# Three tiles through W1 chunk by chunk, earlier W2 loads, the weight sum over more tiles, seven late buffers

### What does this kernel compute?

```python
xn = layernorm(x)                                   # x: (4, 8192, 1024)
# attention-like branch
h = xn @ W1 + b1                                    # 1024 -> 2048
a, g = split(h, 2)
u = a * sigmoid(g)
u = depthwise_conv(u, softmax(conv_shared_weight))  # 15 taps, 16 heads
attn = u @ W2 + b2                                  # 1024 -> 1024
# feed-forward branch
def act_quant(x):
    scale = 127 / clip(max(abs(x), -1), 1e-5)
    return clip(round(x * scale), -128, 127) / scale
def weight_quant(w):
    scale = 1 / clip(mean(abs(w)), 1e-5)
    return clip(round(w * scale), -1, 1) / scale
f = act_quant(xn) @ weight_quant(w1).T              # 1024 -> 4096
f = silu(conv3(f) + conv_b)                         # 3 taps, per channel
f = act_quant(f) @ weight_quant(w2).T               # 4096 -> 1024
out = x + attn + f
```

### Which lines change?

The two column halves of W1 are worked chunk by chunk over tiles 0, 1 and 2, in place of tile by tile; the 16 casts are shared out anew; tiles 1 to 3 have buffers of their own for the normed rows, and tile 3 one for its transpose. Store and read of Tz are issued by ScalarE, between the casts, and not by SyncE. Five loads of W2 stand ahead of the first stores of n. The background loads 0 to 3 are issued inside tile 3. The sum runs over tiles 4 to 17 (SUM_AT 19, QU_FROM 20), with 3 to 5 units a tile, and the ternary units follow with 4 in the first tile and 5 in each of the 12 others. From load 33 of the second pass on, the slots are given by a list with seven buffers. The scale sum is formed after the first half of W1 of tile 19, in the bank of the transposes, so the convolution of that tile is no longer held back.

```diff
-SUM_AT = 17
-QU_FROM = 18
+LATE_SLOTS = (1, 2, 5, 3, 6, 7, 0, 1, 2, 3, 7, 0, 1, 2, 3, 0)
+SUM_AT = 19
+QU_FROM = 20
...
-    return r % 4 if r >= 33 else r % RING
+    return LATE_SLOTS[r - 33] if r >= 33 else r % RING
...
-    return 5 if p in (21, 25, 29, 31) else 4
+    return 4 if p == QU_FROM else 5
 
 
 def mu_step(p):
-    return {4: 4, 15: 5}.get(p, 5 + p % 2)
+    return {4: 3, 5: 4, 9: 4, 13: 4, 17: 4}.get(p, 5)
+
+
+V_CASTS = ((0, 0), (0, 6), (1, 7))
+A_CASTS = ((0, 1), (0, 3), (0, 5), (0, 7), (1, 1), (1, 3), (1, 5))
+P_CASTS = ((0, 2), (0, 4), (1, 0), (1, 2), (1, 4), (1, 6))
...
+    xT3 = q2[:].bitcast(BF16)[:, 0:D]
+    W2f = W2s[:].bitcast(F32)
...
     def xnT_of(p):
+        if p == 3:
+            return xT3
         return xT2 if p == 2 else xnT[:, (p % 2) * D:(p % 2 + 1) * D]
+
+    def xn_of(p):
+
+        return W2f[:, (p - 1) * D:p * D] if 1 <= p <= 3 else xn[:]
...
     def w2_load(e, kc):
-        if kc % 2 == 0:
-            e.wait_ge(v_w1, kc // 2 + 1)
-        else:
-            e.wait_ge(a_w1, kc // 2 + 1)
+        cast_wait(e, 0, kc)
         e.dma_start(out=land[kc], in_=W2_h[kc * 128:(kc + 1) * 128, :]).then_inc(d_w2[kc], 16)
 
     def sp(e):
         sp_x(e, 0)
         sp_x(e, 1)
-        w1_load(e, 0, 0)
         sp_x(e, 2)
-        for kc in range(2, KC, 2):
+        for kc in range(0, KC, 2):
             w1_load(e, 0, kc)
-        for kc in range(KC - 2):
+        e.wait_ge(p_set, 4)
+        e.dma_start(out=scr_n[120:128, :], in_=zrow[0:8, :]).then_inc(d_z, 16)
+        for kc in range(4):
             w1_load(e, 1, kc)
         sp_x(e, 3)
-        for kc in range(KC - 2, KC):
+        for kc in range(4, KC):
             w1_load(e, 1, kc)
-        e.wait_ge(v_f, 1)
-        e.dma_start(out=scr_T.rearrange("(t c) -> t c", t=128), in_=Zs).then_inc(d_t1, 16)
         sp_x(e, 4)
-        e.wait_ge(p_set, 4)
-        e.dma_start(out=scr_n[120:128, :], in_=zrow[0:8, :]).then_inc(d_z, 16)
+        w2_load(e, 0)
+        w2_load(e, 1)
+        sp_x(e, 5)
+        for kc in range(2, 5):
+            w2_load(e, kc)
         sp_n(e, 0)
         sp_n(e, 1)
-        sp_x(e, 5)
-        for kc in range(4):
+        for kc in range(5, KC):
             w2_load(e, kc)
+        sp_x(e, 6)
         sp_n(e, 2)
-        sp_x(e, 6)
-        e.wait_ge(d_t1, 16)
-        e.dma_start(out=Tz[:, 0:NH * TW - 1],
-                    in_=scr_T[0:128 * (NH * TW - 1)].rearrange("(t c) -> t c", t=128)).then_inc(d_t2, 16)
-        for kc in range(4, KC):
-            w2_load(e, kc)
...
+        if kc == 0:
+            e.wait_ge(v_n, 4)
         e.tensor_copy(W2s[:, kc * D:(kc + 1) * D], land[kc]).then_inc(p_w2, 1)
...
-        pool_w1(e, 0)
-        pool_w1(e, 2)
-        pool_w1(e, 4)
-        pool_w1(e, 6)
+        for n in range(5):
+            pool_w1(e, n)
         pool_rstd(e, 3)
         pool_xb(e, 3)
+        pool_w1(e, 5)
         e.dma_start(out=b2b[:], in_=b2b_h[:]).then_inc(d_cw, 16)
         e.dma_start(out=cwc[:], in_=cw_h[:]).then_inc(d_cw, 16)
         e.dma_start(out=cbc[:], in_=cb_h[:]).then_inc(d_cw, 16)
         pool_rstd(e, 4)
         pool_xb(e, 4)
+        for kc in range(2):
+            pool_w2(e, kc)
         pool_rstd(e, 5)
-        for kc in range(4):
+        pool_xb(e, 5)
+        for kc in range(2, KC):
             pool_w2(e, kc)
-        for p in range(3, NT):
-            if p + 2 < NT and p < 5:
-                pool_xb(e, p + 2)
-            if p == 3:
-                for kc in range(4, KC):
-                    pool_w2(e, kc)
+        pool_rstd(e, 6)
+        pool_xb(e, 6)
+        pool_rstd(e, 7)
+        for p in range(5, NT):
             if p == QU_FROM:
                 for _, u in clip_units(p):
                     pool_clip(e, u)
             if p + 3 < NT:
...
+    def pe_w1_chunk(e, p, s, kc):
+
+        g, a = w1_banks(p, s)
+        if kc == 0:
+            e.wait_ge(a_xT, p + 1)
+            if s == 1:
+                e.wait_ge(v_gl[0], p + 1)
+        if p == 0:
+            cast_wait(e, s, kc)
+        lhs = xnT_of(p)[:, kc * 128:(kc + 1) * 128]
+        w = W1s[:, kc * E2:(kc + 1) * E2]
+        e.matmul(g[:, 0:512], lhs, w[:, D + 512 * s:D + 512 * s + 512], start=(kc == 0), stop=False,
+                 skip_group_check=True)
+        e.matmul(a[:, 0:512], lhs, w[:, 512 * s:512 * s + 512], start=(kc == 0), stop=False,
+                 skip_group_check=True)
+        if kc == KC - 1:
+            pe_bias_half(e, p, s)
...
     def pe(e):
         e.wait_ge(d_id, 16)
         pe_tx(e, 0)
-        pe_w1(e, 0, 0, range(0, 5))
         pe_tx(e, 1)
-        pe_w1(e, 0, 0, range(5, KC))
-        pe_bias_half(e, 0, 0)
-        pe_w1(e, 1, 0, range(0, 4))
+        pe_w1_chunk(e, 0, 0, 0)
+        pe_w1_chunk(e, 1, 0, 0)
         pe_tx(e, 2)
-        pe_w1(e, 1, 0, range(4, KC))
-        pe_bias_half(e, 1, 0)
-        pe_w1(e, 2, 0, range(0, KC))
-        pe_bias_half(e, 2, 0)
-        pe_w1(e, 0, 1, range(0, KC))
-        pe_bias_half(e, 0, 1)
-        pe_w1(e, 1, 1, range(0, KC))
-        pe_bias_half(e, 1, 1)
-        pe_tx(e, 3)
-        pe_w1(e, 2, 1, range(0, KC))
-        pe_bias_half(e, 2, 1)
+        pe_w1_chunk(e, 2, 0, 0)
+        for kc in range(1, KC):
+            for p in range(3):
+                pe_w1_chunk(e, p, 0, kc)
+        for kc in range(KC):
+            for p in range(3):
+                pe_w1_chunk(e, p, 1, kc)
+            if kc == KC - 3:
+                pe_tx(e, 3)
         for p in range(3, NT):
-            nx = p + 1 < NT
             if p % 2 == 1 and p >= 5:
                 pe_w2(e, p - 4)
-            if nx:
+            if p > 3 and p + 1 < NT:
                 pe_tx(e, p + 1)
-            if is_conv(p) and p != SUM_AT:
+            if is_conv(p):
                 pe_conv(e, p, 0)
+            pe_w1(e, p, 0, range(0, KC))
+            pe_bias(e, p)
+            if p == 3:
+                pe_tx(e, 4)
             if p == SUM_AT:
                 e.wait_ge(v_sp, 1)
-                e.wait_ge(a_cT, 4 * ((SUM_AT - 3) // 2))
+                e.wait_ge(a_xT, SUM_AT + 2)
                 for k3 in range(3):
-                    i = e.matmul(bC[:, 0:2], onesb[:], rsp[:, 2 * k3:2 * k3 + 2], start=(k3 == 0), stop=(k3 == 2))
+                    i = e.matmul(bTf[:, 0:2], onesb[:], rsp[:, 2 * k3:2 * k3 + 2], start=(k3 == 0), stop=(k3 == 2))
                 i.then_inc(t_sc, 1)
-            pe_w1(e, p, 0, range(0, KC))
-            pe_bias(e, p)
-            if p == SUM_AT:
-                e.wait_ge(v_qs, 1)
-                pe_conv(e, p, 0)
...
-            e.wait_ge(p_w1, KC // 2)
-            e.wait_ge(a_w1, KC)
+            for kc in range(4, KC):
+                cast_wait(e, 1, kc)
...
     def act_xT(e, p):
         e.wait_ge(t_x, p + 1)
-        if p >= 3:
+        if p == 3:
+            cast_wait(e, 1, 0)
+        elif p > 3:
             e.wait_ge(t_w[1], p - 1)
...
     def act(e):
         e.dma_start(out=idb[:], in_=idb_h[:]).then_inc(d_id, 16)
+        e.dma_start(out=fex, in_=csw_h[:]).then_inc(d_c, 16)
+        w1_load(e, 0, 1)
+        w1_load(e, 0, 3)
         e.dma_start(out=rt[:, 512:1026], in_=b1_h[:]).then_inc(d_b1, 16)
-        e.dma_start(out=fex, in_=csw_h[:]).then_inc(d_c, 16)
-        for kc in range(1, KC, 2):
-            w1_load(e, 0, kc)
+        w1_load(e, 0, 5)
+        w1_load(e, 0, 7)
+        act_xT(e, 0)
         e.wait_ge(v_fs, 1)
         e.activation(fex, fex, Act.Exp).then_inc(a_exp, 1)
-        act_w1(e, 0, (1,))
-        act_xT(e, 0)
-        act_w1(e, 0, (3, 5))
         act_xT(e, 1)
-        act_w1(e, 0, (7,))
+        e.wait_ge(d_id, 16)
+        e.activation(sg[:, 0:1], idb[:, 0:1], Act.Sigmoid)
+        act_w1(e, 0)
+        act_w1(e, 1)
+        e.wait_ge(v_f, 1)
+        e.dma_start(out=scr_T.rearrange("(t c) -> t c", t=128), in_=Zs).then_inc(d_t1, 16)
         act_xT(e, 2)
+        act_w1(e, 2)
+        act_w1(e, 3)
         act_sig(e, 0, 0)
+        e.wait_ge(d_t1, 16)
+        e.dma_start(out=Tz[:, 0:NH * TW - 1],
+                    in_=scr_T[0:128 * (NH * TW - 1)].rearrange("(t c) -> t c", t=128)).then_inc(d_t2, 16)
+        act_w1(e, 4)
         act_sig(e, 1, 0)
-        act_w1(e, 1, (1, 3))
         act_sig(e, 2, 0)
-        act_w1(e, 1, (5, 7))
+        act_w1(e, 5)
+        act_w1(e, 6)
+        act_xT(e, 3)
         act_sig(e, 0, 1)
         act_sig(e, 1, 1)
-        act_xT(e, 3)
-        e.wait_ge(d_t1, 16)
+        act_sig(e, 2, 1)
+        act_cv(e, 3, 0)
+        act_sig(e, 3, 0)
+        act_xT(e, 4)
+        act_cv(e, 3, 1)
+        act_cv(e, 3, 2)
         e.wait_ge(d_z, 16)
         for n in range(4):
             bg_load(e, n)
-        for p in range(3, 34):
+        for p in range(4, 34):
...
-        if p:
-            e.wait_ge(v_n, p)
-        e.tensor_scalar(xn[:], xs(p), lnc[:, c + 12:c + 13], lnc[:, c + 15:c + 16],
+        if p >= 4:
+            e.wait_ge(v_n, p if p > 4 else 1)
```

(121 more changed lines are left out.)

6 lines of the change are left out of this document (removed).

### What did one profiled run look like?

The page is one execution under the profiler, slowest core; times in us unless marked ns, Lnnn a source line. Parts: engine busy times, 40 slices in busy tenths (PEclk is TensorE's granted clock), DMA queues, the critical chain, the costliest instruction groups (busy, mean ns, idle before and its releaser), DMA issues.

```text
span 1392.5 us, 28416 instructions; the slowest of 8 cores (1379.7 to 1392.5 us)
## 1 busy us (share of the span) xinstructions
PE 1320.3 (95%) x9183; PEld 803.4 (58%) x9183; DVE 1021.3 (73%) x1929; ACT 772.5 (55%) x1151; POOL 499.0 (36%) x313
## 2 busy tenths in 40 slices
PE   3599998999999979999999999999999999999998
PEld 1244444444444656666666666666666666666653
DVE  6545654766763687878888788888887888888874
ACT  2337666356666675555555555555555555555540
POOL 3321111354654014424333343243342533334335
PEclk9889999999999999999999999999999999999999
DMA  9978999438987202322242132321431223213223
GB/s 270 303 260 277 323 321 299 143 107 278 278 249 249 76 17 40 76 54 63 50 104 63 47 67 72 77 63 47 93 75 49 63 57 97 63 46 73 71 56 91
DMA packets 86128, 177.82 MB, mean 128 GB/s; under 512 B 40888, under 2 KB 41032, under 8 KB 85984
## 3 DMA queue, kind: packets, MB, share of 16 engines
q1 hardware_dynamic: 63376, 96.88, 22.0%
q10 hardware_dynamic: 17792, 61.77, 14.6%
q0 software_dynamic: 4816, 17.37, 8.0%
HBM read 124.28 MB, written 42.81 MB: 120 GB/s over the span
## 4 chain that ended last, share of the span: by engine, by line
PE 84%; DMA 8%; SPq 2%; issue 2%; ACT 2%; DVE 1%; ACTq 0%; POOL 0%; DVEq 0%; POOLq 0%
PE bk L648 31%; PE bk L666 15%; PE bk L668 8%; PE bT L668 8%; PE bk L571 6%; PE bk L573 6%; PE bk L631 3%; PE bk L632 3%; DMA q<-fw1t 3%; DMA q<-fw2t 2%; DMA Tz<-scr_T 2%; PE bC L613 2%; SPq L347 2%; DMA scr_T<-stg 1%; PE bT L544 1%
## 5 line engine op out<-in xcount | busy, mean ns | idle before, releaser
L648 PE MATMUL bk<-nTw,q 128*128 128x258 bf16 x4096 | 496.3, 273 | 11.2 <-DVE y L1094 10.7
L830 ACT ACTIVATE tapA<-bk,cb_c,cw_c 128x256 f32<-128x256 f32 x512 | 287.5, 562 | 362.6 <-PE bk L648 345.2
L648 PEld LDWEIGHTS bk<-nTw,q 128*128 128x128 fp8e4 x4096 | 398.9, 98 | 112.4 <-issue 19.3
L666 PE MATMUL bk<-q,n2T 128*128 128x512 fp8e4 x1024 | 388.1, 379 | 1.7 <-DVE n2T L1144 1.6
L1087 DVE SCALAR_TENSOR_TENSOR tapA<-bk,cw_c,tapA 128x256 f32<-128x256 f32 x512 | 241.0, 479 | 150.1 <-ACT tapA L830 148.3
L532 POOL TENSOR_TENSOR qt<-h2a,s2b 128x1024 f32<-128x1024 f32 x64 | 157.2, 2462 | 332.0 <-DVE n2T L1144 180.4
L532 POOL TENSOR_TENSOR qt<-h2b,s2b 128x1024 f32<-128x1024 f32 x64 | 158.3, 2484 | 254.7 <-DVE n2T L1144 160.3
L1094 DVE SCALAR_TENSOR_TENSOR y<-bk,cw_c,tapA 128x256 f32<-128x256 f32 x512 | 221.8, 473 | 0.3
L571 PE MATMUL bk<-W1s,xnT 128*128 128x512 bf16 x512 | 198.6, 388 | 7.2 <-DVE W1s L984 5.4
L573 PE MATMUL bk<-W1s,xnT 128*128 128x512 bf16 x512 | 198.1, 387 | 0.0
L668 PE MATMUL bk<-q,n2T 128*128 128x512 fp8e4 x512 | 194.0, 379 | 0.0
(11 more groups left out here) (106 smaller groups left out, 1324.9 us busy)
## 6 DMA issues: line engine op xcount, KB each, us to landing
stg<-fw2t ACTq DMA_DIRECT2D x40, 512.0 KB, 10.7
xr<-xin SPq DMA_DIRECT2D x33, 512.0 KB, 12.9
scr_r<-rt SPq DMA_DIRECT2D x32, 512.0 KB, 7.3
ro<-scr_r SPq DMA_DIRECT2D x32, 512.0 KB, 3.6
ro<-xin POOLq DMA_DIRECT2D x32, 512.0 KB, 6.0
out<-ro SPq DMA_DIRECT2D x32, 512.0 KB, 2.8
q<-fw1t ACTq DMA_DIRECT2D x31, 512.0 KB, 12.6
q<-fw2t ACTq DMA_DIRECT2D x24, 512.0 KB, 14.9
```

What stands on the lines that cost most here:

```text
L648: i = e.matmul(bank[:, 0:258], q1[:, kc * HID + hc * 128:kc * HID + (hc + 1) * 128], nTw[:, o:o + 258], start=(kc == 0), stop=(kc == KC - 1))
L666: e.matmul(b0[:, 0:512], lhs, q2[:, hc * D:hc * D + 512], start=(hc == 0), stop=(hc == HC - 1))
L830: e.activation(tapA[:, (k % 4) * WIN:(k % 4 + 1) * WIN], bank[:, 1:1 + WIN], Act.Identity, bias=cbc[:, hc:hc + 1], scale=cwc[:, hc * 3 + 1 ...
```

### How fast was the old version?

| what | value |
|---|---|
| time, median of 3 runs (lowest) | 1393.63 us (1392.19) |
| profiled execution, its own time | 1394.03 us |
| its span (core 7, the slowest) | 1392.5 us |
| spans of the 8 cores | 1379.7 to 1392.5 us |
| TensorE busy | 1320.3 us (95%) |
| VectorE, ScalarE, GpSimd busy | 1021.3, 772.5, 499.0 us |
| HBM read, written | 124.28 MB, 42.81 MB |

### What happened to the run time?

Slower: a run takes 0.67% more time than it did.

The changed kernel takes 1403.15 us (median of 12 runs), the kernel before 1393.28 us in the same session: ratio 1.0067, 95% interval 1.0053 to 1.008. It is 0.7% slower. The forecast was 1372 us, range 1361 to 1383. In some executions the cores of a die run at a lower granted clock and the time is longer; the medians here take in all executions, the ratios and intervals only those without it.

What follows compares the result with a forecast made beforehand. The prediction took the first stage to be held by TensorE's wait for Tz at the start, then by the transfers. Tile 19 starting 17 to 26 us earlier, middle 22, gave 1393.6 - 22 = 1372 us, range 1361 to 1383.

Steps and rivals of the forecast that it cites:

- Store and read of the filter matrix leave the crowded queue: At the start: Tz's store goes out near 21 us and its read lands near 50, instead of 72.1.
- W1 chunk by chunk ends tiles 0 to 2 near 43 us: At the start: tiles 0 to 2 finish W1 with its last chunk, at about 43 us.
- tile 3 therefore starts 22 us earlier: At the start: with Tz there near 50 us, tile 3 starts 22 us earlier.
- The idle time between 200 and 240 us goes: First stage: the sum's last load has until tile 17, not 15, so TensorE's 7.1 us idle time goes.
- gain of 17 to 26 us: First stage: tile 19 starts at 235 to 244 us, before at 261; middle of the gain 22 us.
- The transfers set a floor: Weight sum: same bytes plus 2.6 MB (8.5 us) land by 241 us; filling half-idle transfers can offset some 9 us.
- Five units a tile need 318 GB/s: Later first-stage tiles: 2.6 MB of units and 1.3 MB of other traffic per 12.3 us tile; no stall expected.
- the kept units: Ternary pass: units that need no load, said to cover its first three tiles.
- The strongest way to slower: Late weight loads stall each of 12 tiles by 4 us, 48 against 22 gained: 1420 us; slower by over 2%: 0.04.

### Why was the prediction wrong?

The prediction was 1372 us, a gain of 22 us; measured was a loss of 0.7% (1403.15 against 1393.28 us). The main cause has two parts, and each was taken away alone.

- **The last pass over the FFN weights was squeezed into tiles 20 to 32, and the transfers of these tiles came too late.** TensorE idles 9.2 us between 340 and 440 us (before 0.6), and on the slowest core runs there at a granted clock of 0.91 in the mean. With only half of the bytes in each of these weight loads, and all else as changed (its weights are not the reference's), that idle time is 0.5 us, and the kernel is 13 us faster than the changed one (ratio to before 0.9973, against 1.0067). With the old schedule of the weight passes put back it is 0.7 us.
- **The loads of W2 were put ahead of the stores of n, the normed rows quantized for the FFN.** The first store stood behind five of them and landed at 61.9 us; a norm write, a cast of W1 and TensorE stood behind it in turn, 13.7 us. With the two first stores ahead of the loads, the kernel is 7 us faster than the changed one (ratio 1.0015).

With both taken away (the stores first and the old schedule of the weight passes) the kernel is 0.4% faster than the kernel before (ratio 0.9957).

The timelines show where the time went. The table has when TensorE transposes a tile, in us against the kernel before (minus is earlier), mean of the 8 cores, one execution each. The changed kernel, the one with later window transposes and the one with half of the bytes are alike up to tile 6 and differ there by up to 2.8 us, so smaller differences say little.

| kernel | tile 6 | tile 19 | tile 28 | tile 32 |
|---|---|---|---|---|
| changed | +4.1 | -5.0 | -4.9 | +4.9 |
| changed, old schedule of the weight passes | +3.5 | +3.6 | +3.5 | +3.7 |
| changed, two stores ahead of the loads of W2 | -6.1 | -15.4 | -15.3 | -4.2 |
| both of these | -5.7 | -5.5 | -5.5 | -5.3 |
| changed, window transposes at tiles 29 and 31 | +2.9 | -6.4 | -6.3 | -6.4 |
| changed, half the bytes in the last pass | +1.3 | -8.0 | -7.8 | -8.0 |

The new start gains nothing by tile 6 and costs 1 to 4 us, the sum over more tiles wins 9 us by tile 19, and tiles 28 to 32 lose 10 us.

Step by step:

- *Store and read of the filter matrix leave the crowded queue, and the matrix is there near 50 us, not 72.* Right, and more so: read issued at 34.0, there at 43.1.
- *W1 chunk by chunk ends tiles 0 to 2 near 43 us, and tile 3 therefore starts 22 us earlier.* This step failed. TensorE gets the last chunk at 63.5 us, and tile 3's convolution starts at 67.7 us in the mean of the cores, before at 68.9: 1.3 us. The prediction took the longest wait away and did not ask what ended second. The diff showed it: five loads of W2 moved ahead of the first store, three buffers for the stored rows, and VectorE's cast of the last chunk listed behind the norm write of tile 3. With the stores first, the last chunk comes at 51.0 us (core 0) and tile 3 does start 15 us earlier than before. But even that lead shrinks to 6 us by tile 6: TensorE waits for VectorE and GpSimd between its transposes of tiles 5 and 6.
- *The idle time between 200 and 240 us goes.* Right: 0.2 us in the mean of the cores, before 4.4. With the old tiles for the sum it is back, 4.2 us. The price was taken from the slowest core (7.1 us), which is more than the mean has. The forecast has tile 17 start at 235.6 us in the kernel before; the trace has TensorE inside tile 15 there (tile 17 is transposed at 242.02 us on that core). Its gain of 17 to 26 us compares the same place two tiles later, so it does not change by this; measured at tile 19 it is 5.0 us, and with the stores first 15.4 us.
- *The transfers set a floor: the same bytes must land by the end of the sum.* No run with the sum over 14 tiles reaches it: even with the stores first, TensorE idles only 0.2 us from 200 to 240 us. With the stores first and the old passes (ratio 0.9957), the lead is 5.7 us at tile 6 and 5.5 us at tile 19, so between these tiles the sum takes nothing of it.
- *Five units a tile need 318 GB/s, but the kept units and seven buffers cover it, so no stall.* This step failed too, and it is the costlier. The 318 GB/s stood beside the 308 GB/s that the profile of the kernel before shows from 200 to 240 us, where TensorE waits for loads, and was argued away. Left out were the two DMA transposes at tiles 24 and 28, which bring the first windows of the second stage: on the changed kernel they take 30.0 us to land (before 13.6), the weight loads beside them 18.1 and 19.9 us (before 7.7 and 12.4), and the loads of x behind them in SyncE's queue 20.3 us (before 14.1). On three of the eight cores it is x, and not a weight load, that TensorE's longest wait there goes back to. No help from the seven buffers shows: with four, the ratio to before is 1.0053.
- *The strongest way to slower: late loads stall each of 12 tiles by 4 us, 1420 us.* Late transfers are the mechanism that came, but not in each tile: the loss falls between tiles 28 and 32 and is 10 us there, not 48. It had a chance of 0.04 together with all else over 2%; a smaller form of it should have moved the middle of the range.
- The clock was left out. After a long wait the matmuls run at half clock for a while (0.50 from 60 to 70 us, after idle time from 50 us on). TensorE's busy time grew by 3.7 us in the mean of the cores, of 7.0 us by which the mean span grew.

The two losses do not add up to a simple sum, since the first stage ends when the last weights are there. Made faster at the start alone, the kernel waits 14.0 us from 340 to 480 us, not 10.8.

The loss before tile 32 takes both the dense loads and the transposes. With the old, less dense passes and the transposes at the same tiles, TensorE idles 0.7 us from 340 to 440 us. With the dense loads and the transposes moved to tiles 29 and 31, tile 32 comes 6.4 us earlier than before, as tile 28 does. But then the loss comes after it: idle time from 440 to 480 us is 7.5 us (changed kernel 1.6), and the ratio is 1.0027.

What stays open: whether the dense loads alone would lose time at the end of the stage, and how the loss divides between bandwidth and the time that a transpose keeps SyncE's queue. A run without the transposes, with them in another queue, or with the late loads spread over the freer stretch from 260 to 340 us (transfers at 0.25 to 0.70 there), was not tried.

### What carries over to other kernels?

When a change takes the longest wait away, follow the next lists in order: for each engine, what stands ahead of the work that the critical engine will then need, and which transfer frees its buffer. A load moved ahead of a store also moves everything that waits for the store's buffer. And moving background work to later tiles is no gift of time: count its bytes in the tiles that remain, together with every other transfer of that stretch, and where the need is near the rate that the profile shows, take the stall into the forecast. Ask also what a slow transfer keeps waiting behind it in its own queue.

### What did the runs show of the hardware?

- While the second of the two DMA transposes ran beside dense loads, the transfers were busy (1.21 of the engines' time from 400 to 420 us) but moved only 147 GB/s; from 420 to 440 us it was 306 GB/s at 0.92. The kernel before shows the same beside its first transpose: 146 GB/s at 1.20 from 360 to 370 us. Busy time by stretch, kernel after, core 0:

```profile
400.00:420.00 20.00, 19.99 (x164) 9.80 (x162) 10.54 (x17) 13.23 (x17) 10.91 (x9) 1.00 1.21 147
420.00:440.00 20.00, 15.33 (x77) 6.43 (x76) 7.74 (x10) 8.47 (x9) 11.29 (x10) 0.83 0.92 306
```

- The first transpose kept SyncE's queue 9.52 us before and 18.35 us after, and the loads of x behind it were issued only then. With half of the bytes in the weight loads it was 5.6 us. Timeline of SyncE, kernel before, core 7:

```profile
352.40 9.52 SPq L357 DMA_TRANSPOSE nTw<-scr_n  x1
```

and kernel after, core 0:

```profile
342.96 18.35 SPq L371 DMA_TRANSPOSE nTw<-scr_n  x1
361.43 0.51 SPq L353 DMA_DIRECT2D scr_r<-rt  x1
362.04 0.39 SPq L358 DMA_DIRECT2D xr<-xin  x1
```

- A 256 KB store behind five 512 KB loads in one queue took 20.08 us to land (41.85 to 61.9 us). Issued ahead of these five, it still took 12 to 16 us (the 8 cores). The section "Queues, rings and completion order" of the Trainium skill's page "DMA: Bandwidth & Descriptors" says that each transfer engine takes the descriptors of one issuer's ring in order. The trace agrees: the read of the filter matrix, issued by ScalarE at 34.0 us while SyncE's queue was full, landed in 9.1 us; in the kernel before, issued in SyncE's queue behind loads, it took 26.92 us.
